# Masking more of the first product's weight tiles in quarters, and a shorter ending for the last output tile

### Which function is being tuned?

```python
def _layernorm(x, axis=-1, eps=1e-5):
    m = jnp.mean(x, axis=axis, keepdims=True)
    v = jnp.var(x, axis=axis, keepdims=True)
    return (x - m) / jnp.sqrt(v + eps)

def _L0_attn_ref(data, weight, mask):
    ...
    block_mask = mask.reshape(nb, BLOCK_H, kb, BLOCK_W).astype(jnp.float32).sum(axis=(1, 3)) > 0
    elem_mask = jnp.repeat(jnp.repeat(block_mask, BLOCK_H, axis=0), BLOCK_W, axis=1)
    w_masked = weight * elem_mask.astype(weight.dtype)
    return jnp.einsum('bsk,nk->bsn', data, w_masked)

def _L0_ffn_ref(x, W_base, b_base, W_router, A, B):
    ...
    topk_probs, topk_idx = jax.lax.top_k(jax.nn.softmax(x_flat @ W_router.T, axis=-1), 2)
    topk_probs = topk_probs / jnp.sum(topk_probs, axis=-1, keepdims=True)
    combine = jnp.einsum('nk,nke->ne', topk_probs, jax.nn.one_hot(topk_idx, 8, dtype=x.dtype))
    h = jnp.einsum('nd,erd->ner', x_flat, A)
    expert_out = jnp.einsum('ner,eor->no', h * combine[:, :, None], B) * 2
    return x_flat @ W_base.T + b_base + expert_out   # reshaped

x = x + _L0_attn_ref(_layernorm(x, axis=-1), L0_attn_weight, L0_attn_mask)
x = x + _L0_ffn_ref(_layernorm(x, axis=-1), ...)
```

### What was edited?

`NQ = 8`: tiles 3 to 8 are loaded and masked in quarters too, each quarter with a semaphore of its own, and TensorE waits for them quarter by quarter. In the last output tile, the formula (nbc * q + product) * rbc + bias + X1 is rearranged to product * rbc + (nbc * q * rbc + bias + X1); the term in the second bracket is worked out for all three pieces once the column sum q is there, ahead of the first piece's own two operations.

```diff
+NQ = 8
...
-        sWq = [[... for q in range(4)] for n in (1, 2)]
+        sWq = [[... for q in range(4)] for n in range(1, NQ + 1)]
...
             def load_quarters(n):
+                if n >= NWB:
+                    g.wait_ge(sP, n - NWB + 1)
                 for q in range(4):
-                    g.dma_start(W[:, n, 1024 * q:1024 * (q + 1)], w1_in[n, :, 1024 * q:1024 * (q + 1)],
+                    g.dma_start(W[:, n % NWB, 1024 * q:1024 * (q + 1)], w1_in[n, :, 1024 * q:1024 * (q + 1)],
                                 max_dma_last_dim=8192).then_inc(sWq[n - 1][q], 16)
...
             for n in range(3, NT):
                 load_mask(n)
-                load_w1(n)
+                if n <= NQ:
+                    load_quarters(n)
+                else:
+                    load_w1(n)
...
             def mask_weights(n):
...
+                compare_all(n)
+                if 1 <= n <= NQ:
+                    mask_quarters(n, range(4))
+                    return
...
                 if i == 0:
                     own(v.tensor_copy(qr[:, 0:1], colsum(slot)))
-                own(v.scalar_tensor_tensor(tt_[:, lo:hi], nbc[:, lo:hi], qr[:, 0:1], piece(slot, c)[:, 0:hi - lo],
-                                           op0=ALU.mult, op1=ALU.add))
-                own(v.tensor_tensor(uu_[:, lo:hi], tt_[:, lo:hi], rbc[:, lo:hi], op=ALU.mult))
-                v.scalar_tensor_tensor(yst[n % NST][:, lo:hi], uu_[:, lo:hi], bias[:, n:n + 1], X1[:, n, lo:hi],
-                                       op0=ALU.add, op1=ALU.add).then_inc(sY, 1)
+                    for _, a, b in order:
+                        own(v.scalar_tensor_tensor(uu_[:, a:b], nbc[:, a:b], qr[:, 0:1], rbc[:, a:b],
+                                                   op0=ALU.mult, op1=ALU.mult))
+                        own(v.scalar_tensor_tensor(uu_[:, a:b], uu_[:, a:b], bias[:, n:n + 1], X1[:, n, a:b],
+                                                   op0=ALU.add, op1=ALU.add))
+                own(v.tensor_tensor(tt_[:, lo:hi], piece(slot, c)[:, 0:hi - lo], rbc[:, lo:hi], op=ALU.mult))
+                v.tensor_tensor(yst[n % NST][:, lo:hi], tt_[:, lo:hi], uu_[:, lo:hi], op=ALU.add).then_inc(sY, 1)
...
             for n in range(1, NT):
                 slot = n % 2
-                if n >= 3:
-                    t.wait_ge(sMk, n - 1)
+                if n > NQ:
+                    t.wait_ge(sMk, n - NQ + 1)
                 if n >= 2:
                     t.wait_ge(sEv, n - 1)
                 for kt in range(NT):
-                    if n < 3 and kt % 8 == 0:
+                    if n <= NQ and kt % 8 == 0:
                         t.wait_ge(sMq, 4 * (n - 1) + kt // 8 + 1)
                     ins = mm3(slot, n, kt, X, kt == 0, kt == NT - 1)
```

More of the change, by code:

```diff
@@ L99, in build_core_program @@
         sW = [e(nc.semaphore(f"weight_slot{i}_landed")) for i in range(NWB)]
-        sWq = [[e(nc.semaphore(f"weight_tile{n}_quarter{q}_landed")) for q in range(4)] for n in (1, 2)]
+        sWq = [[e(nc.semaphore(f"weight_tile{n}_quarter{q}_landed")) for q in range(4)] for n in range(1, NQ + 1)]
         sBp = e(nc.semaphore("lora_b_landed"))
@@ L148, in w_landed @@
         def w_landed(i):
-            return 16 * (i // NWB + (0 if i % NWB in (1, 2) else 1))
+            return 16 * (i // NWB - 1 if i > NQ else 1)
         def prog_sync(y):
@@ L269, in reduce_mask, with compare_all @@
                 v.tensor_tensor(ms[:, n % 2, :], m[:, 0:128], m[:, 128:256], op=ALU.add).then_inc(sRed, 1)
-            def compare_quarters(n):
+            def compare_all(n):
                 v.wait_ge(sBd, n + 1)
@@ L274, in compare_quarters @@
                     v.wait_ge(sMk, 1)
+                elif 3 <= n <= NQ + 2:
+                    v.wait_ge(sMq, 4 * (n - 2))
+                elif n > NQ + 2:
+                    v.wait_ge(sMk, n - NQ - 1)
                 own(v.tensor_single_scalar(mb[:, n % 2, :], pM[:, 0:128], 0.0, op=ALU.is_gt))
@@ L280, in mask_quarters @@
                     v.wait_ge(sWq[n - 1][q], 16)
-                    w4 = W[:, n, 1024 * q:1024 * (q + 1)].rearrange("p (k r j) -> p k r j", k=8, j=4)
+                    w4 = W[:, n % NWB, 1024 * q:1024 * (q + 1)].rearrange("p (k r j) -> p k r j", k=8, j=4)
                     v.tensor_tensor(w4, w4, mbn[:, 8 * q:8 * (q + 1)].unsqueeze(2).broadcast_to([128, 8, 32, 4]),
@@ L351, in prog_vector @@
             reduce_mask(1)
-            compare_quarters(1)
+            compare_all(1)
             mask_quarters(1, (0, 1))
@@ L360, in prog_vector @@
             evict1_psum(0)
-            compare_quarters(2)
+            compare_all(2)
             mask_quarters(2, (0, 1, 2, 3))
@@ L443, in prog_vector @@
             v.wait_ge(sY, n)
-            for i, (c, lo, hi) in enumerate(((2, 684, 1024), (0, 0, 342), (1, 342, 684))):
+            order = ((2, 684, 1024), (0, 0, 342), (1, 342, 684))
+            for i, (c, lo, hi) in enumerate(order):
                 v.wait_ge(sF, NT + i)
@@ L467, in block_sums @@
                     t.wait_ge(sMk, 1)
-                elif n in (2, 3):
+                elif 2 <= n <= NQ + 1:
                     t.wait_ge(sMq, 4 * (n - 1))
-                elif n >= 4:
-                    t.wait_ge(sMk, n - 2)
+                elif n > NQ + 1:
+                    t.wait_ge(sMk, n - NQ)
                 t.matmul(pM[:, 0:128], bdb[:], ms[:, n % 2, :],
```

### What did one profiled run look like?

One profiled execution on the slowest core, in us unless ns is written; L12 is line 12 of the kernel. 1 busy time (PEld: TensorE's weight loads), 2 busy tenths in 40 slices (PEclk: granted clock), 3 DMA queues, 4 the chain that ended last, 5 costly groups with the idle time before them and its releaser, 6 DMA issues.

```text
span 1023.9 us, 15402 instructions; the slowest of 8 cores (1018.7 to 1023.9 us)
## 1 busy us (share of the span) xinstructions
PE 973.4 (95%) x6699; PEld 629.5 (61%) x6699; DVE 430.8 (42%) x488; ACT 74.8 (7%) x79; POOL 84.6 (8%) x124
## 2 busy tenths in 40 slices
PE   0659899999999999999999999999999999999998
PEld 0226566666666666666666666666666666666665
DVE  3015666666556765576524322222222212221223
ACT  1642000000000000000002000000000000000000
POOL 7000111100110011001000000000000000000000
PEclk9979999999999999999999999999999999999999
DMA  9999999999999999999448266555665566556611
GB/s 134 167 163 168 171 170 169 168 170 153 149 145 146 142 149 145 145 150 146 79 77 125 46 141 124 95 108 106 125 100 106 104 124 107 102 103 122 113 52 42
DMA packets 36867, 129.22 MB, mean 126 GB/s; under 512 B 2496, under 2 KB 3136, under 8 KB 36800
## 3 DMA queue, kind: packets, MB, share of 16 engines
q0 software_dynamic: 31616, 111.16, 71.2%
q1 hardware_dynamic: 5184, 17.08, 4.3%
HBM read 222.60 MB, written 16.78 MB: 234 GB/s over the span
## 4 chain that ended last, share of the span: by engine, by line
PE 88%; DMA 6%; another core or an unknown queue 4%; DVE 1%; issue 0%; POOL 0%; DVEq 0%; POOLq 0%
PE pslot L460 84%; DMA W<-w_in 6%; PE pslot L598 1%; PE pslot L623 1%; PE pstat L478 1%; DVE W L294 0%; PE pmisc L472 0%; POOL MK L170 0%; DVE MK L263 0%; PE pmisc L492 0%; DVE MK L264 0%; PE pstat L510 0%; DVE tt__51 L448 0%; DVE X L451 0%
## 5 line engine op out<-in xcount | busy, mean ns | idle before, releaser
L460 PE MATMUL pslot<-X,W 128*128 128x342 bf16 x6144 | 921.6, 309 | 22.4 <-DMA X<-xt_in 19.0
L460 PEld LDWEIGHTS pslot<-X,W 128*128 128x128 bf16 x6144 | 596.5, 98 | 335.7 <-issue 34.5
L431 DVE SCALAR_TENSOR_TENSOR tt__51<-nbc,pslot 128x1026 f32<-128x1026 f32 x31 | 39.9, 1288 | 313.4 <-PE pslot L598 313.4
L329 DVE SCALAR_TENSOR_TENSOR tt__51<-nbc,pslot 128x1026 f32<-128x1026 f32 x32 | 41.2, 1288 | 118.8 <-PE pslot L460 118.8
L294 DVE TENSOR_TENSOR W<-W,mb 128x4096 bf16<-128x4096 bf16 x30 | 68.8, 2292 | 10.2 <-DMA W<-w_in 5.3
L243 ACT ACTIVATE sq<-X 128x1024 bf16<-128x1024 bf16 x32 | 33.8, 1057 | 413.4 <-PE pstat L478 266.8
L263 DVE TENSOR_TENSOR MK<-MK 128x2048 bf16<-128x2048 bf16 x32 | 39.0, 1219 | 55.7 <-DMA MK<-mk_in 55.7
L209 POOL DMA_DIRECT2D W<-w_in x32 | 22.8, 713 | 444.9 <-PE pslot L598 389.2
L170 POOL DMA_DIRECT2D MK<-mk_in x32 | 23.2, 725 | 345.9 <-DVE ms L269 345.0
L437 DVE SCALAR_TENSOR_TENSOR X<-uu__52,cst,X 128x1024 f32<-128x1024 f32 x31 | 39.8, 1285 | 5.1 <-DVE uu__52 L434 4.7
L335 DVE TENSOR_TENSOR X<-uu__52,X 128x1024 bf16<-128x1024 f32 x32 | 39.2, 1225 | 3.3
(11 more groups left out here) (96 smaller groups left out, 146.1 us busy)
## 6 DMA issues: line engine op xcount, KB each, us to landing
W<-w_in POOLq DMA_DIRECT2D x62, 1024.0 KB, 12.8
MK<-mk_in POOLq DMA_DIRECT2D x32, 1024.0 KB, 12.0
yt_out<-X SPq DMA_DIRECT2D x31, 512.0 KB, 8.4
X<-xt_in POOLq DMA_DIRECT2D x16, 512.0 KB, 38.6
W<-w_in POOLq DMA_DIRECT2D x8, 256.0 KB, 71.5
W<-a_in POOLq DMA_DIRECT2D x1, 1024.0 KB, 10.3
X<-b_in POOLq DMA_DIRECT2D x1, 1024.0 KB, 16.6
yt_out<-X SPq DMA_DIRECT2D x2, 171.0 KB, 2.4
```

The costliest lines, as they stand in the source:

```text
L329: v.scalar_tensor_tensor(as3(tt_[:]), as3(nbc[:]), colsum(slot), pieces3(slot), op0=ALU.mult, op1=ALU.add).then_inc(sEv, 1)
L431: v.scalar_tensor_tensor(as3(tt_[:]), as3(nbc[:]), colsum(slot), pieces3(slot), op0=ALU.mult, op1=ALU.add).then_inc(sFe, 1)
L460: ins = t.matmul(piece(slot, c), lhs(i, kt), src[:, kt, PC * c:PC * (c + 1)], start=start, stop=stop, skip_group_check=True)
```

### How fast was the old version?

| what | value |
|---|---|
| median of three runs | 1024.28 us |
| profiled execution, its time | 1025.41 us |
| profiled execution, span of core 5 | 1023.9 us |
| TensorE busy, core 5 | 973.4 us (95%) |
| VectorE busy, core 5 | 430.8 us (42%) |
| DMA engines, mean rate from 60 to 200 us, core 5 | 168 GB/s |

### Did it help?

About level: a run takes 0.22% more time than it did.

The kernel became slower: 1026.22 us median of 21 runs against 1023.83 us of the kernel before beside it, a ratio of 1.0022 with a 95% interval of 1.0014 to 1.0031, so about 2.3 us. (Medians are over all runs; a ratio leaves out runs in which a whole die was disturbed, so it can differ from the quotient of the medians.)

The account below looks back on a forecast made before the run. TensorE was taken to bound the kernel (95% busy on core 5). Core 5 loses 4.2 and 0.7 us, reaching 1019.0; the slowest core gains 4.7, taking the median from 1024.28 to 1019.6; predicted 1019.7 us, range 1018.0 to 1022.3.

Parts of the forecast that it names:

- The wait at tile 3: Start of weight tile 3, core 5: TensorE's 2.71 us wait for the masked tile would go, 4.2 us with the slowed clock.
- 1.5 us of fallen clock: The 63 matmuls behind tile 3's wait on core 5: a granted clock of 0.76 costs another 1.5 us, which would go.
- the forecast's own figure: Whole span of core 5: 1023.9 - 4.2 - 0.7 = 1019.0 us.
- The last piece: End of the kernel: two operations of 0.52 us in place of three, 0.67 us less with the gap.
- Quarters would cost VectorE about 0.8 us a tile: Masking of weight tiles: four quarters of 0.69 us and gaps for 2.29, in a stage where VectorE has slack.
- Tile 4 would be just in time: Start of tile 4: mask lands about 118.4 us, first quarter ready about 126.8, TensorE comes at 126.9.
- later tiles gain room: Tiles after tile 4: they would gain room; no size given.
- strongest other way: Tile 4's block sums and start: later landings, TensorE waits, clock falls, about 1028 us; slower by over 0.3% had 0.03.

### Why was the prediction wrong?

The forecast was about 1019.7 us, more than 4 us less than before; the kernel took 1026.2 us and got 0.22% slower. The main cause of the measured outcome is that a weight tile loaded by four transfers takes longer than one loaded by a single transfer, in a stage in which the DMA engines show as fully busy throughout. Mask and weight tiles come through that one queue in turn, so each mask behind a quartered weight tile lands later: 13.8 us from mask to mask in place of 12.4, mask 8 at 171.8 us in place of 166.0 (means of 8 cores). TensorE then waits 1.0 to 2.9 us at the block sums of mask 8 on 7 of 8 cores, and 0.6 to 1.7 us at tiles 4 and 5 on 6 of 8. With the loads of tiles 3 to 8 made whole again and all else as changed, the kernel took 0.29% less than before (ratio 0.9971, interval 0.9959 to 0.9984), where the change as it stands has 1.0022 (1.0014 to 1.0031): 5 us between them for nothing but the loads. There the masks came 12.7 us apart, as with the loads of before on the same chip, and no core waited at the block sums of mask 8.

Point by point:

- **The wait at tile 3 would go, 2.7 us and 1.5 us of fallen clock on the slowest core.** Right: in the trace after, no core waits there. That core 5's span fell from 1023.9 to 1019.0 us, the forecast's own figure, is luck: core 5 was 1.7 us earlier in that execution before any changed tile, and lost 1.98 us at the block sums of mask 8, which wasn't forecast. On core 6 waits and fallen clock came to 6.2 us, and its span grew from 1021.3 to 1023.9.
- **The last piece would end 0.67 us sooner.** Right in kind: spans end 3.8 us after the last product's closing matmul begins, before 4.5 to 4.8. With this part alone it was 3.9 to 4.4 us, and the ratio was 0.9995 (0.9983 to 1.0006): not against it, and too small to be told from nothing in the timing.
- **Quarters would cost VectorE about 0.8 us a tile.** Too high and harmless: four quarters take 2.50 us in a row, 0.2 more than the whole mask's 2.29. VectorE stands idle 2 to 5 us before each of masks 4 to 8 on core 6, waiting for the mask to land.
- **Tile 4 would be just in time because its mask lands at 118.4 us, and "later tiles gain room".** This is the step that failed. It took the landings from the trace of the kernel before, as if four transfers cost no more than one: the price of the further transfers was put at nothing, and measured 1.4 us a tile. The sum that was missing can be made from the traces. The room is the time from a mask's being added up to TensorE's coming to sum its blocks. TensorE needs 14.5 us a tile. With masks every 12.4 us the room grows by 2.1 us a tile; with masks every 13.8 us by 0.7. In tile 7 the program takes the block sums (of mask 8) at step 8 of the tile's 32 and no longer at step 22, which takes 14 steps, 6.2 us, of the room at once. On core 5 the room at mask 4 was 5.3 us before; after the change, with TensorE no longer held at tile 3, it was 1.6 us (added up at 119.3, TensorE there at 120.9). Four tiles at 2.1 us would still have left 3.8 us at mask 8; four at 0.7 leave it 1.8 short, and core 5 waits 1.98 us there. Tile 7 is the narrow place, and the forecast looked only at tile 4. With those block sums put back to step 22 for masks 8 to 11, and the masks as late as ever, the ratio was 0.9990 (0.9977 to 1.0003), not to be told from no change, but 3.2 us less than the changed kernel.
- **Smaller transfers would land later and TensorE would wait at tile 4's block sums and start: the forecast had this as its strongest other way, at 1028 us.** That is the kind of mechanism that came, at 1026.2 us, with the longest waits not at tile 4 but at the block sums of mask 8, and without VectorE's extra work as a cause; the forecast had given only 3% to slower by over 0.3%, and 20% to all that lies within 0.3%. The row that argued for it was in reach: the whole stage runs with its DMA engines shown as fully busy, at 168 GB/s, so there was no idle time of theirs in which a price per transfer could have been hidden.

The order of sizes by parts, with the new ending in all: quarter masks alone -2.5 us (0.9971 against 0.9995, one chip), quarter loads alone about +2.4 us (+3.5 with the one run at 1037.5 us counted; another chip), both together +2.8 us (1.0022 against 0.9995). The parts don't add up: once the loads are in quarters, masking in quarters brings nothing. It takes away the wait at tile 3, but a TensorE that isn't held there comes early to the late mask 8: with both, 7 cores wait for it, with quarter loads and whole masks 2 cores. What the change was after was in the masks; the loads only cost.

Quartering tile 3 alone wasn't the way out either. It gave a ratio of 1.0000: mask 4 came 14.7 us after mask 3 in place of 12.6, tile 4 was masked as a whole, and TensorE stood 2.4 us there on all eight cores.

The Trainium skill, page "DMA: Bandwidth & Descriptors", section "Bandwidth", has the rule to batch transfers to 1 MiB or more; the direction agrees with the trace here, 143 GB/s in place of 174 on core 6 from 111 to 118 us, and 162 in place of 170 from mask 3's landing to mask 8's, when the 1 MB transfers of the weights are cut in four. Its section "Anatomy of one DMA — SWDGE (gpsimd) path" gives a fixed part of about 2.0 us for each transfer. By that figure three more transfers would be an estimated 6 us a tile if nothing overlapped. Measured in this full queue was 1.4 us for the three on the mean, and 2.1 us where tile 3 alone was loaded so; most of it does overlap, and the rest is still enough.

What stays open: what in a further transfer costs the 0.3 to 0.7 us. The runs separate it from the size of the packets (0.2 us a tile), and no further. On core 6 the lower rate explains 3 of the 8 us by which mask 3's landing and mask 8's moved apart; in the other 5 us it moved 0.8 MB more than before between those two landings, and why no run tests. Nor is it known why the price is uneven: from mask 5 to mask 6 the quarter loads cost nothing (12.3 us, against 12.4 before). Nor does a single pair of traces show the whole 2.3 us: the time is that of the slowest of eight cores, and which core that is, and whether its clock falls behind a wait, changes from run to run.

### What carries over to other kernels?

To let the first part of a tile through sooner, split the work on it and not its load: where the queue is full, as here, further transfers made what came behind them later, also the transfers of another tensor. Before splitting a load, work out for each stage how much room the landings have before their users, tile by tile, and look for a place further on where the program takes that room away at once (here the block sums that move from step 22 to step 8). And when an engine is sped up, look for the next event that it will wait for, in all tiles behind and not in the next one alone.

### What did the runs show of the hardware?

- Four GpSimd-issued, casting transfers of 256 KB in place of one of 1 MB made mask and weight together 1.4 us slower on the mean of eight cores (12.4 to 13.8 us; 0.7 to 1.7 us on each core), and 2.1 us slower where one weight tile alone was loaded so, with the DMA engines shown as fully busy either way (share 1.01 at 143 GB/s, 1.03 at 174). Packets of half the size in one transfer cost 0.2 us.
- The later landings weren't the rate alone: from mask 3's landing to mask 8's, core 6 moved 10.62 MB at 170 GB/s with whole loads and 11.41 MB at 162 with quarters, so by mask 8's landing more of what was requested behind it had moved.
- TensorE's granted clock, which falls from full (2.4 GHz) to half (1.2 GHz), didn't follow the length of a wait strictly. Behind waits of 2.4 us the next 69 matmuls took 11.9 us on five cores and 10.3 on three of the same kernel; waits of 2.12 and 2.71 us were followed by a fall, others of 2.40, 2.65 and 2.74 us weren't; the six of 2.9 us and more all were. A fall cost 1.4 to 1.7 us, once 2.8 (behind a wait of 3.67 us). So a forecast that a wait has its fall with it holds for the one trace, not for the next run.
